# Three layer-one results split into bfloat16 halves before their transposes and output products

### What is the reference?

```python
def _L0_conv_ref(z, mask, ln_w, ln_b, W_ap, b_ap, W_ag, b_ag, W_bp, b_bp, W_bg, b_bg, W_z, b_z):
    z_norm = _layer_norm(z, ln_w, ln_b)
    m = mask[..., None]
    a = (z_norm @ W_ap + b_ap) * jax.nn.sigmoid(z_norm @ W_ag + b_ag) * m
    b = (z_norm @ W_bp + b_bp) * jax.nn.sigmoid(z_norm @ W_bg + b_bg) * m
    out = jnp.einsum('bikc,bkjc->bijc', a, b)
    return z + (out @ W_z + b_z)

def _L1_conv_ref(pair_repr, ln1_w, ln1_b, left1, left2, right1, right2, ln2_w, ln2_b, out_w, gate):
    x = _layernorm(pair_repr, ln1_w, ln1_b)
    left = jax.nn.sigmoid(x @ left1) * (x @ left2)
    right = jax.nn.sigmoid(x @ right1) * (x @ right2)
    p = jnp.einsum('nsre,nkre->nske', left, right)
    p = _layernorm(p, ln2_w, ln2_b)
    g = jax.nn.sigmoid(jnp.einsum('nsrz,zy->nsry', x, gate))
    return pair_repr + jnp.einsum('nrse,ez->nsrz', p, out_w) * g
```

### What does the change do?

`quad` holds float32 results. Once a group of 8 channels is filled, a subtraction writes value minus its own upper 16 bits (read as bfloat16) over the lower 16 bits, in place, so that each 32-bit word holds a high and a low bfloat16. GpSimd does this for groups 0 to 6 of the first three results, VectorE for group 7. A step then transposes 8 columns of 128 interleaved bfloat16 values (instead of 4 pairs of columns in float32), copies 128x1024 bfloat16 out of PSUM, and multiplies each column by the high and by the low part of W_z, rows doubled (16 products of 64 columns instead of 4 of 128 columns in float32). GpSimd also makes the two parts of W_z at the start. The fourth result keeps its float32 path.

```diff
@@
         quad_0 = quad[:, :, :].rearrange("p j c -> p (j c)")
+        quad_parts = quad_0.bitcast(BF16).rearrange("p (j c a) -> p j c a", c=C, a=2)
@@
+        overs = opair[:, :, :].rearrange("p n k -> p (n k)").bitcast(BF16).rearrange("p (t k) -> p t k", k=P)
@@
+        def split_by_pool(n):
+            return n < GROUPS_C - 1
+
+        def split_group(engine, q, n, done):
+            cs = slice(CG * n, CG * (n + 1))
+            engine.tensor_tensor(quad_parts[:, :, cs, 0], quadrant(q)[:, :, cs], quad_parts[:, :, cs, 1],
+                                 ALU.subtract).then_inc(done, 1)
@@ GpSimd, each tick, after low, masks, centre and before root
+                if OTHERS_AT + 5 <= t < OTHERS_AT + 7:
+                    prepare_z(t - OTHERS_AT - 5)
+                past = unit_at(t - 1)
+                if past and past[0] < 3 and past[1] % 2 and split_by_pool(past[1] // 2):
+                    split(past[0], past[1] // 2)
@@ ScalarE, turn_out
-                if m < P_BASE:
+                if in_parts(m):
+                    a.activation(overs_of(m), ps_ov, ACT.Copy).then_inc(turned_out, 1)
+                elif m < P_BASE:
@@ VectorE, each tick, after the mask unit and before the rest
+                past = unit_at(t - 1)
+                if past and past[0] < 3 and past[1] % 2 and not split_by_pool(past[1] // 2):
+                    split(past[0], past[1] // 2)
                     root_in_gap()
@@ TensorE, turn
-                    pe.wait_ge(quad_done, after(GROUPS_C * (o // STEPS + 1) - 1))
-                    if o < 3 * STEPS:
-                        src = quadrant(0)[:, c0:c0 + COLS].rearrange("p (a b) c -> p a (b c)", b=2)
+                    if in_parts(m):
+                        q = o // STEPS
+                        pe.wait_ge(split_p, (GROUPS_C - 1) * (q + 1))
+                        pe.wait_ge(split_v, q + 1)
+                        for n in range(COLS):
+                            last = nc.tensor.transpose(ps_ov[:, n, :], quad_parts[:, c0 + n].rearrange(
+                                "p c a -> p (c a)"), ident_b[:, :])
+                        last.then_inc(turned, 1)
+                        return
@@ TensorE, mix
+                    if in_parts(m):
+                        for n in range(COLS):
+                            for part in range(2):
+                                last = mm(mixed_in(m)[:, n, :], overs_of(m)[:, n, :], w_z[:, part, :],
+                                          start=False, stop=part == 1, skip_group_check=True)
+                        last.then_inc(mixed, 1)
+                        return
```

More of the change, by code:

```diff
@@ L447, in triangle_layers @@
         w_gate = sb("w_gate", [P, 2, C], BF16)
-        w_out = [sb(f"w_out{n}", [P, P]) for n in range(2)]
+        w_out = sb("w_out", [P, P])
         w_pairs = sb("w_pairs", [P, P])
+        w_z = sb("w_z", [P, 2, C], BF16)
         bz_rows = sb("bz_rows", [P, C], BF16)
@@ L456, in triangle_layers @@
         ps_t = ctx.enter_context(nc.psum_tensor("ps_t", [P, COLS // 2, P], F32))
+        ps_ov = ps_t[:, :, :].rearrange("p n j -> p (n j)").bitcast(BF16).rearrange("p (t j) -> p t j", j=P)
         mask_table = ps_t[:, :, :].rearrange("p (kh op) j -> p kh op j", op=2)
@@ L498, in triangle_layers @@
         contracted, quad_done = sem("contracted"), sem("quad_done")
+        split_p, split_v = sem("split_p"), sem("split_v")
         turned, turned_out = sem("turned"), sem("turned_out")
@@ L575, in triangle_layers @@
         bz_rest = [temp(P, C) for _ in range(2)]
+        raw_z = temp(P, C)
         bz_part = [temp(P, C // 2).bitcast(BF16) for _ in range(3)]
@@ L581, in triangle_layers, with overs_of, in_parts @@
         opair_2 = masks[:, 0].rearrange("p h n -> p (h n)").rearrange("p (n k) -> p n k", k=P)
+        overs_2 = masks[:, 0].rearrange("p h n -> p (h n)").bitcast(BF16).rearrange("p (t k) -> p t k", k=P)
         def opair_of(m):
             return opair_2 if PAIRED <= m < P_BASE and m % 2 else opair[:, :, :]
+        def overs_of(m):
+            return overs_2 if PAIRED <= m and m % 2 else overs
+        def in_parts(m):
+            return m < X_BASE + 3 * STEPS
+        def split_by_pool(n):
[4 more added lines that the diff above has]
+                                 ALU.subtract).then_inc(done, 1)
         def pairs_of_buffers(m):
@@ L619, in triangle_layers @@
         act_loads.append((bz, row(b_z).broadcast_to([P, C])))
-        loads_diag = [(w_out[n][h * C:(h + 1) * C, h * C:(h + 1) * C], w)
-                      for n, w in enumerate((W_z, out_w)) for h in range(2)]
+        loads_diag = [(w_out[h * C:(h + 1) * C, h * C:(h + 1) * C], out_w) for h in range(2)]
+        loads_diag += [(raw_z[h:P:2, :], W_z) for h in range(2)]
         loads_diag += [(w_pairs[h:P:2, h * C:(h + 1) * C], W_z) for h in range(2)]
@@ L793, in _ @@
             g.memset(ident[:, :], 0.0).then_inc(idents, 1)
-            for w in (*w_out, w_pairs):
+            for w in (w_out, w_pairs):
                 last = g.memset(w[:, :], 0.0)
@@ L833, in prepare_bias, with prepare_z, split @@
                     link(last)
+            def prepare_z(n):
+                if n == 0:
+                    link(g.tensor_copy(w_z[:, 0, :], raw_z))
+                else:
+                    link(g.tensor_tensor(w_z[:, 1, :], raw_z, w_z[:, 0, :], ALU.subtract))
+            def split(q, n):
+                pool.wait_ge(quad_done, after(GROUPS_C * q + n))
+                split_group(g, q, n, split_p)
             def mask_operand(n):
@@ L1112, in keep_other @@
                 if i == len(OTHER_SETS) - 1:
-                    dve.wait_ge(prep_p, 10)
+                    dve.wait_ge(prep_p, 12)
                 v.tensor_tensor(sets[n][0][:, 1, :], prep_ps[n][:, 0:w], sets[n][0][:, 0, :],
@@ L1170, in mask_unit, with split @@
                     [P, high_kh - low_kh, CG // 2, P]), ALU.mult).then_inc(masked_v, 1)
+            def split(q, n):
+                dve.wait_ge(quad_done, after(GROUPS_C * q + n))
+                split_group(v, q, n, split_v)
             def statistics(m, between=None):
@@ L1304, in _ @@
                     mask_unit(unit[0], unit[1] + 1)
+                    root_in_gap()
+                past = unit_at(t - 1)
+                if past and past[0] < 3 and past[1] % 2 and not split_by_pool(past[1] // 2):
+                    split(past[0], past[1] // 2)
                     root_in_gap()
@@ L1480, in turn @@
                 if m < P_BASE:
-                    pe.wait_ge(quad_done, after(GROUPS_C * (o // STEPS + 1) - 1))
-                    if o < 3 * STEPS:
-                        src = quadrant(0)[:, c0:c0 + COLS].rearrange("p (a b) c -> p a (b c)", b=2)
-                    else:
-                        src = quadrant(3)[:, :, :, c0 // 2:c0 // 2 + COLS // 2].rearrange("p c b n -> p n (c b)")
+                    if in_parts(m):
[7 more added lines that the diff above has]
+                        return
+                    pe.wait_ge(quad_done, after(4 * GROUPS_C - 1))
+                    src = quadrant(3)[:, :, :, c0 // 2:c0 // 2 + COLS // 2].rearrange("p c b n -> p n (c b)")
                 else:
@@ L1498, in mix @@
                 if m < P_BASE:
-                    layer, w = 0, w_out[0] if o < 3 * STEPS else w_pairs
+                    layer, w = 0, w_pairs
                     if o == 0:
@@ L1512, in mix @@
                         pe.wait_ge(biased, o - 1)
+                    if in_parts(m):
[5 more added lines that the diff above has]
+                        return
                 else:
-                    layer, w = 1, w_out[1]
+                    layer, w = 1, w_out
                     pe.wait_ge(scaled, after(m - P_BASE - 1))
```

### What does the profiler show before the change?

How to read it: one execution, slowest core, us unless ns; L and a number is a source line. 1 busy time by engine, 2 the same in 40 slices (tenths; PEclk the granted TensorE clock), 3 DMA queues, 4 the chain that set the end, 5 groups by cost and what they waited for, 6 DMA issues and landing times.

```text
span 893.5 us, 25158 instructions
## 1 busy us (share of the span) xinstructions
PE 787.1 (88%) x9246; PEld 760.2 (85%) x9246; DVE 670.5 (75%) x1967; ACT 591.9 (66%) x816; POOL 601.3 (67%) x581
## 2 busy tenths in 40 slices
PE   3765767699899999999999999999999999899775
PEld 2655656699898999899998998999999999899775
DVE  6999998885799689974677887159924993277695
ACT  3999897477575378535677776368835883367674
POOL 6989996541799069924996666347933883289686
PEclk9999899899999999999999999999999999999999
DMA  4446664889997289599767789939952996957685
GB/s 133 117 119 192 204 198 153 283 291 352 289 353 244 78 245 349 154 310 353 222 189 223 235 273 326 335 120 325 325 177 79 307 310 213 319 193 228 220 270 181
DMA packets 154448, 211.89 MB, mean 237 GB/s; under 512 B 10712, under 2 KB 92888, under 8 KB 152280
## 3 DMA queue, kind: packets, MB, share of 16 engines
q1 hardware_dynamic: 153764, 210.21, 73.0%
q10 hardware_dynamic: 564, 0.08, 0.1%
HBM read 126.37 MB, written 83.89 MB: 235 GB/s over the span
## 4 chain that ended last, share of the span: by engine, by line
PE 42%; POOL 19%; DVE 13%; issue 12%; DMA 6%; ACT 6%; SPq 3%; POOLq 0%; DVEq 0%; ACTq 0%
PE bank L1468 16%; POOL rstd L853 7%; PE bank L1447 6%; PE ps_w L1517 6%; PE bank L1448 6%; POOL words L872 5%; DVE stats L1197 5%; DMA xin<-in_x_dram 4%; PE ps_t L1491 3%; POOL words L879 2%; DVE words L1283 2%; POOL xin L885 2%; DMA chunk<-xt 2%; PE ps_x L1528 1%; PE ps_x L1517 1%
## 5 line engine op out<-in xcount | busy, mean ns | idle before, releaser
L1468 PE MATMUL bank<-rhs,lhs 128*128 128x128 f32 x1536 | 225.8, 280 | 6.6 <-DVE lhs L1166 4.6
L1468 PEld LDWEIGHTS bank<-rhs,lhs 128*128 128x128 f32 x1536 | 199.1, 195 | 8.1 <-issue 6.4
L853 POOL TENSOR_TENSOR rstd<-var,minus_half 128x8 f32<-128x8 f32 x112 | 199.4, 1781 | 8.8
L851 POOL TENSOR_TENSOR var<-stats,c_eps 128x8 f32<-128x8 f32 x112 | 30.9, 276 | 186.8 <-DVE stats L1197 186.6
L879 POOL TENSOR_TENSOR words<-words 128x504 bf16<-128x504 f32 x96 | 103.8, 1081 | 52.3 <-DVE words L1283 51.3
L960 ACT ACTIVATE sig<-bank 128x512 f32<-128x512 f32 x192 | 114.7, 610 | 30.6 <-PE bank L1448 28.5
L872 POOL TENSOR_TENSOR words<-xin,stats 128x504 f32<-128x504 f32 x116 | 123.4, 1065 | 10.0 <-PE ps_x L1528 6.5
L996 ACT ACTIVATE xt<-ps_x 128x1024 bf16<-128x1024 bf16 x96 | 98.2, 1023 | 37.6 <-PE ps_x L1528 30.9
L1197 DVE BATCH_NORM_STATS2 stats<-xin 128x6 f32<-128x128 f32 x464 | 114.6, 283 | 7.0 <-DMA xin<-in_x_dram 6.6
L1528 PE MATMUL ps_x<-ident_b,words 128*128 128x128 bf16 x1024 | 81.3, 224 | 31.9 <-POOL words L879 31.0
L1283 DVE TENSOR_TENSOR words<-words,rstd 128x504 f32<-128x504 f32 (+1 forms) x112 | 77.9, 696 | 40.3 <-POOL words L872 38.9
(11 more groups left out here) (166 smaller groups left out, 2172.5 us busy)
## 6 DMA issues: line engine op xcount, KB each, us to landing
chunk<-xt SPq DMA_DIRECT2D x80, 512.0 KB, 4.9
xin<-in_x_dram SPq DMA_DIRECT2D x116, 256.0 KB, 4.0
xt<-xt SPq DMA_DIRECT2D x56, 512.0 KB, 5.3
x<-xin SPq DMA_DIRECT2D x52, 256.0 KB, 4.5
xin<-x SPq DMA_DIRECT2D x51, 256.0 KB, 5.2
out_dram<-xin SPq DMA_DIRECT2D x51, 256.0 KB, 4.6
spill<-lhs SPq DMA_DIRECT2D x8, 1024.0 KB, 5.7
chunk<-xcol SPq DMA_DIRECT2D x16, 512.0 KB, 5.0
```

The source lines that it names most:

```text
L853: g.tensor_tensor(rstd[:, m % 2], var[:, m % 2], minus_half[:, :], ALU.pow).then_inc(rooted, 1)
L1468: last = mm(bank[:, n], operand_of(q // 4, "lhs", kh)[:, c, :], operand["rhs"][:, kh, c, :], start=kh == 0, stop=kh == HALVES - 1)
```

### How fast was the old version?

| what | value |
|---|---|
| median of 3 runs | 894.58 us (894.35 to 894.85) |
| the profiled execution | 895.35 us, of it the span 893.5 us |
| TensorE matmul (PE) busy | 787.1 us, 88% |
| VectorE (DVE) busy | 670.5 us, 75% |
| GpSimd (POOL) busy | 601.3 us, 67% |
| ScalarE (ACT) busy | 591.9 us, 66% |
| chain that ended last | PE 42%, POOL 19%, DVE 13%, issue 12% |
| `turn_out` copy of layer one, line 978 | 128x512 float32, about 600 ns |
| copy of 128x1024 bfloat16 from PSUM, line 996 | 1023 ns |

### What did the forecast say?

TensorE was taken as always busy, but GpSimd as also limiting the residual phases. 894.6 - 7 (gains) + 8 + 1 + 1.4 (splits) came near 898, set at 897 us for overlapping stalls; range 886 to 906, 8 times in 10.

### What happened to the run time?

Run time went up by 0.75%.

| | median | range |
|---|---|---|
| before | 894.72 us, 4 runs | 894.35 to 895.94 |
| after | 901.76 us, 4 runs | 900.56 to 902.78 |
| ratio | 1.0075 | 95% interval 1.0049 to 1.0100 |

What follows compares the result with a forecast made beforehand.

Steps and rivals of the forecast that it cites:

- What a residual step saves on TensorE: Residual steps over the first two results: output product about 0.46 for 0.89 us, transposes even, some 0.43 us saved per step.
- That GpSimd keeps the pace of the residual phases: Residual phases: GpSimd, busy 29.37 of 30 us, keeps its work, so TensorE's 20 us saving isn't gained in full.
- The gain of 7 us from the first steps of each phase: First five or so steps of each phase, before GpSimd is loaded, and its last few per cent: about 7 us gained.
- two splits stand ahead of the last steps in GpSimd's order: Contraction after a residual phase: two GpSimd splits, 2.1 to 3.9 us each, delay the last steps; 4 us on each of two.
- The first contraction: Splits in the first contraction, where GpSimd is lighter, were to cost 1 us.
- VectorE's own split of the last group: VectorE's split, about 1.3 us, delays the first transposes and next products by some 0.7 us, twice.

### Why was the prediction right in direction, and where its steps failed?

The main cause of the loss: a split on GpSimd stretches a VectorE operation with two inputs in SBUF that overlaps it, by up to 1.7 us. The kernel became 7 us slower (894.72 to 901.76 us) because in the second and third contraction VectorE's normalisations (the products of the centred x with its factor) took 2.36 for 0.67 us and its masks (the products that prepare TensorE's operands) up to 2.91 for 1.2 us, and TensorE waited for the masks: 5.6 us in the second contraction, where it had waited 0.9. In the third, after waits of 1.37 and 1.85 us, TensorE's clock also fell to 1.2 GHz, which took another 1.7 us. With each split on GpSimd replaced by a pow of 128x8 elements, which holds GpSimd nearly as long (1.63 for 1.89 us) at the same place but leaves the VectorE operation beside it at 0.69 us, the kernel took 894.95 us beside 894.92 for the kernel before; with no splits at all, 893.39.

Point by point:

- What a residual step saves on TensorE: right. The output product was to take 0.46 for 0.89 us, and does (245.00 to 245.46), and the transposes are even at 0.45 us.
- That GpSimd keeps the pace of the residual phases: right. In 30 us of the third phase GpSimd is busy 29.4 us before and after, while TensorE went from 29.9 to 26.8.
- The gain of 7 us from the first steps of each phase: too large. Without the splits the kernel gained 1.5 us (ratio 0.9987, interval 0.9972 to 1.0002). By its trace it was 1.6 us ahead at the eleventh residual step of the first phase and hardly further ahead at that of the second: what it gained in the second phase, 0.7 us, it had lost in the contraction just before. The mean granted clock of its timed executions was a little lower (0.980 beside 0.987), which may hide a part of the gain.
- The step that failed is the mechanism of the loss, "two splits stand ahead of the last steps in GpSimd's order", with 4 us for each of two contractions. They did lose 6.1 and 5.5 us, but hardly by that. With the pow in the same place of the order they lost 1.4 and 1.8 us, against 0.65 and 0.7 with nothing there, so the order costs at most about 1 us each; and in that trace the first units of the two contractions took 1.6 and 1.3 us longer than before because TensorE's clock was at 1.2 GHz, which is more than this difference. And with the splits moved behind the last steps, where the order can't hurt those, the kernel still took 900.95 us: the masks took 2.91 us there, one every 2.83 us, and TensorE waited 0.78 us at each unit. The prediction used an undisturbed and a stretched GpSimd time (2.1 to 3.9 us) and didn't ask what the same overlap does to VectorE. The trace before had it: two masks of the second contraction took 2.05 for 1.2 us, and the low half on GpSimd (the subtraction that makes the lower bfloat16 part of the normalised x) that overlapped one of them took 1.95 for 1.03.
- The first contraction: 1 us forecast; the last group's copy came 0.57 us late. Without any splits it came 0.41 us late, but 0.3 us of that is that kernel's own slower copy, so the splits cost about half a microsecond. Beside a split the normalisation with its factor in PSUM took 0.67 us there, its usual time.
- VectorE's own split of the last group (1.4 us): 0.7 us, twice, was forecast. Between the third and the fourth contraction the changed kernel lost 2.4 us, the one with pow 1.5 and the one without splits 0.2. TensorE's transposes waited 0.8 us for this split there, 0.4 us behind the second contraction and 0.3 us behind the first. So the size forecast is about right for one place of three; the other two are small.
- What was lost at that entry was partly made good: over the third phase the changed kernel regained 3.6 us (its delay against the kernel before went from 12.09 to 8.48), the one with the splits and the old float32 products only 1.0 (10.09 to 9.08). So the shorter products do help where TensorE, late against GpSimd, sets the pace. But behind this phase the kernel with the old products regained 2.9 us and the changed one 1.3, and by the medians they end level: 901.64 and 901.76 us.

The forecast was 897 us; the measured time lies inside its range of 886 to 906, but 5 us above it. By the trace's shifts the changed kernel stood 1.4 us ahead at the eleventh step of the first phase, lost 6.1 in the second contraction, gained 0.6 in the second phase, lost 5.5 in the third contraction and 2.4 at the entry of the fourth, regained 3.6 over it and 1.3 behind it: 14.0 lost less 6.8 gained, 7.2 us, as the spans differ (900.7 less 893.5). Against that stood losses of 10.4 and gains of 7. That the gains come out near 7 is luck: by the same count the kernel with the splits and the old products lost 12.9 and gained 6.7 us (its clock did not fall in the first phase, which is part of that), so these gains can't be credited to the shorter products. The losses of the contractions, sized from the wrong mechanism, are the term that was too small, and the gain of the products the one that was too large.

The stretching is what the Trainium skill, in "SBUF — State Buffer", section "SBUF: two separate sides", describes as an exclusive lock: a VectorE operation with two inputs in SBUF blocks against a GpSimd operation that reads SBUF, for the whole of the one that started first. The rows agree for the splits: a normalisation that started 0.07 us after a split of 1.89 us ended 0.54 us after it, and its own time is 0.67 us; with its second input in PSUM the same operation took 0.67 us beside a split. For the pow, which reads SBUF too, they don't agree: the same normalisation started 0.07 us after a pow of 1.63 us and took 0.69 us. The measurement decides: what counts here is also which GpSimd operation it is.

What stays open: by which property the pow leaves VectorE alone (its 8 elements per partition or its operation), how the 6.8 us that went with the pow divide between the stretched normalisations, the stretched masks and the clock that fell behind the waits; and how much of the shorter products' gain the lower mean clock hides.

### What carries over to other kernels?

Before work is put on an idle GpSimd, list what VectorE does in the same stretch and whether it reads two SBUF tensors: the price is the overlap, paid by both engines (a mask 2.91 for 1.2 us, a split 2.87 for 1.89), and it reaches the critical path wherever VectorE feeds TensorE with little lead. Look for operations in the old trace that already take two durations (here 1.2 and 2.05 us): they show the price before anything is built. To tell an engine's order from contention, put another operation of the same duration in the same place, and compare TensorE's clock in both traces before the rest is called the order's cost. And shorter matrix products in a phase that GpSimd paces become idle time; ask which engine sets the step before TensorE's saving is counted.

### What did the runs show of the hardware beyond that?

- Sixteen products of 128 rows and 64 bfloat16 columns, each with a weight load of its own, went by at 0.029 us each, about half of the 0.056 us of those with 128 columns (eight transposes from 244.55 to 245.00). Halving the columns about halved the time, although each product still loads 128 rows of weights.
- ScalarE's copy of 128x1024 float32 from PSUM into every other bfloat16 place took 1.31 to 1.33 us, where the float32 copy of the same values took 1.02.
- A split of 1,024 elements on GpSimd, tensor_tensor in place with bfloat16 out, took 1.89 us by itself, on VectorE 1.39 us. Where masks overlapped it, GpSimd's went up to 2.96 us: both engines pay.
- VectorE operations that read one tensor, or the second one from PSUM, kept their time beside a split: the multiplication of 128x504 by a factor in PSUM took 0.67 us, where the same one with the factor in SBUF took 2.36 us.
